# Issuing the last two groups of expert weights behind the first gate rows, on the queue of SyncE

## Chip, cores and metric

One core of a Trainium2 chip runs the whole kernel. The metric is the device time of one launch in microseconds (us). Before the change the median of three runs is 439.18 us (437.38 to 439.7).

## What is computed

One post-layernorm decoder layer over four sequences of 256 tokens with 256 features, in fp32:

```python
x = _layernorm(x + _L0_attn_ref(x, ...), axis=-1)          # 16 heads, 4 key heads, D = 128, window of 128
x = _layernorm(x + _L0_xattn_ref(x, ctx_1024, ...), axis=-1)
x = _layernorm(x + _L0_ffn_ref(x, ...), axis=-1)           # 2 shared and 16 routed experts of width 176
...
h = relu(einsum('td,ndf->ntf', flat, shared_w1) + shared_b1[:, None, :])
out = flat + einsum('ntf,nfd->td', h, shared_w2) + shared_b2.sum(0)
scores = sigmoid(flat @ centroids.T) + bias                # the best 4 of 16, normalised: gating
for each routed expert: rout += (relu(flat @ w1 + b1) @ w2 + b2) * gating[:, expert, None]
```

The change touches only how the weights of the feed-forward part reach the core.

## The kernel before

It is written engine by engine: five programs, each in its own fixed order, that meet in semaphores. First four turns of attention, one for each sequence; then the feed-forward part. The feed-forward part takes the 18 experts as one matrix of F = 3168 hidden rows, cut into NC = 25 chunks of 128 rows (the last has 96). Tokens are taken in two halves of 512, so the loop has NI = 50 steps: step i is chunk c = i mod 25 of half i // 25.

For each chunk:

- `split(c)` on ScalarE (lines 919 and 920) rounds the raw weights `w1_raw` and `w2_raw` of the chunk into a high part (`w_early` for c < 9, `w_late` from 9 on). It waits first for the load semaphore `ld_w[g]` of the chunk's weight group g. `split_low(c)` on GpSimd (lines 1466 and 1469) makes the low part `w_lo`. Both only in the first half.
- `up(i)` on TensorE multiplies by w1 into one of three banks, `relu(i)` on ScalarE (line 927) makes `hid`, `gate(i)` on VectorE (line 1109) multiplies it by `gate_rows`, `hid_high(i)` on ScalarE (line 939) and `hid_low(i)` on VectorE (line 1096) split it, and `down(i)` on TensorE multiplies by w2 into the sum.
- `gate_rows` has three buffers. They are filled by `load_gates(i)` on SyncE: a DMA for each expert in the chunk, which reads the expert's row of 512 gates from `gates_d` in DRAM once for each partition. Chunks 0 and 1 belong to the shared experts and are not gated (UNGATED = 2). `store_gates(h)` writes the gates of half h to `gates_d` first.

Weight groups, by chunk: group 0 has chunks 0 and 1, group 1 has 2 to 7, group 2 has 8 to 15, group 3 has 16 to 24.

Orders that matter here. TensorE runs `up(i + 3)` and then `down(i)` in step i, and in step 4 two slots of the last sequence's cross attention (line 719) after `down(4)`. VectorE runs in step i `gate(i)`, then `hid_low(i - 1)`, then other work (in step 5 the copy of `x1T`, line 1188). ScalarE runs in step i `relu(i)`, `hid_high(i - 1)`, `split(i + 3)`. `hid` has two buffers, so `relu(i)` waits for `hid_low(i - 2)`.

SyncE issues all the DMAs, one after the other, on one queue: the loads of the attention, the weight loads from line 568 on once the last sequence's projections are done, `store_gates(0)` (line 588), then `load_gates` for chunks 2, 3 and 4, and from chunk 5 on one `load_gates(i)` behind each wait for `gated` (the count of finished `gate` operations) of three chunks earlier. A wait on SyncE holds all that is behind it.

Of the kernel before, what the change touches and what calls it, by code (L numbers as in the profile page):

```python
# [42 lines left out]
NS, NR, KR, FF = 2, 16, 4, 176  # L43
NE = NS + NR
F = NE * FF
NC = -(-F // P)
LAST = F - (NC - 1) * P
# [167 lines left out]
def gate_parts(i):  # L215

    c = i % NC
    parts, row, end = [], max(c * P, NS * FF), c * P + rows_of(i)
    while row < end:
        expert = row // FF  # L220
        stop = min(end, (expert + 1) * FF)
        parts.append((expert - NS, row - c * P, stop - c * P))
        row = stop
    return parts
# [34 lines left out]
def decoder_layer(nc, x, ctx_in, wq, wk, wv, wo, xwq, xbq, xwk, xbk, sw1, sb1, sw2, sb2,  # L259
                  rw1, rb1, rw2, rb2, cent, gbias, cos_c, sin_c, mask_c, ident_c, out, gates_d):  # L260
    es = ExitStack()
    with es:
        def sb(name, shape, dt=F32, where=es):
            return where.enter_context(nc.sbuf_tensor(name, shape, dt))

        def sem(name):
            return es.enter_context(nc.semaphore(name))
# [104 lines left out]
        w2_raw = sb("w2_raw", [P, NC, C], F32, raw)  # L372
# [38 lines left out]
        ld_ctx, ld_small, ld_w = sem("ld_ctx"), sem("ld_small"), [sem(f"ld_w{g}") for g in range(4)]  # L411
# [59 lines left out]
        def w_group(c):  # L471
            return [g for g, (_, _, a, z) in enumerate(W_GROUPS) if a <= c < z][0]
# [27 lines left out]
        def _(sp):  # L500
# [58 lines left out]
            r2 = rw2.rearrange("e f c -> (e f) c")  # L559
            full, part = SF // P, SF % P  # L560
            first = P - part
            row_of = lambda c: first + (c - full - 1) * P

            def load_w1(g):
                a, z = W_GROUPS[g][0:2]
                src, a0 = (s1, 0) if a < NS else (r1, NS)
                for k in range(KC):
                    sp.dma_start(w1_v[:, k, a:z], src[:, k, a - a0:z - a0]).then_inc(ld_w[g], 16)

            def load_w2(g, a, z):  # L570
                sp.dma_start(w2_raw[:, a:z, :], r2[row_of(a):row_of(z)].rearrange("(n p) c -> p n c", p=P)).then_inc(ld_w[g], 16)
# [4 lines left out]
            sp.dma_start(w2_raw[0:part, full, :], s2[full * P:SF]).then_inc(ld_w[1], 16)  # L576
            sp.dma_start(w2_raw[part:P, full, :], r2[0:first]).then_inc(ld_w[1], 16)
            load_w2(1, full + 1, 8)
            load_w1(2)
            load_w2(2, 8, 16)  # L580
            load_w1(3)
            load_w2(3, 16, NC - 1)
            sp.dma_start(w2_raw[0:LAST, NC - 1, :], r2[row_of(NC - 1):NR * FF]).then_inc(ld_w[3], 16)

            def store_gates(h):

# [4 lines left out]
            def load_gates(i):  # L591

                for expert, a, z in gate_parts(i):
                    sp.dma_start(gate_rows[a:z, i % 3, :],
                                 gates_d[i // NC, expert:expert + 1, :].broadcast_to((z - a, HALF))).then_inc(ld_gates[i % 3], 16)
# [10 lines left out]
            sp.wait_ge(turned, head_count(B - 1, H - 1))  # L606
            for i in range(UNGATED, UNGATED + 3):
                load_gates(i)

            for i in range(UNGATED + 3, NC):  # L610
                sp.wait_ge(gated, gate_count(i - 3))
# [483 lines left out]
        def _(e):  # L1095
# [141 lines left out]
            def residual(b, _):  # L1237
                e.wait_ge(attn_done, b + 1)
                if not (isinstance(b, int) and b == 0):
                    e.wait_ge(projected, slot_count(b - 1, "y"))  # L1240
                    e.wait_ge(kept, b)
                nc.vector.tensor_tensor(xln[:], attn_bank[:].rearrange("p (t c) -> p t c", t=TT),
                                        res[:, bass.ds(b * TT, TT), :], ALU.add).then_inc(res_done, 1)
# [199 lines left out]
        def _(e):  # L1443
# [28 lines left out]
            def keep(b, _):  # L1472

                e.wait_ge(ln_done, 2 * b + 2)
                e.sem_inc(pool_passed, 1)
                nc.gpsimd.tensor_copy(res[:, bass.ds(b * TT, TT), :], xln[:]).then_inc(kept, 1)
# [90 lines left out]
```

## Time and profile before

| | |
|---|---|
| median of 3 runs | 439.18 us |
| the profiled execution | 439.18 us, its span 437.4 us |
| TensorE busy | 403.0 us, 92% of the span |
| VectorE, ScalarE, GpSimd busy | 310.1, 257.1, 181.4 us |
| weights of groups 0 to 3 issued | 247.48 to 264.06 us |
| feed-forward loop | from about 281 us to the end |

The page of the profile has the busy times, the span in 40 slices, the chain of work that ended last and the DMA issues. The other views are answers of the trace: the waits of an engine, the instructions in order of time, and busy time, granted clock and DMA rate of any stretch. All times in them are microseconds from the start of the span.

### The profile page before, as it was taken

Reading aid. Unit: us, or ns where it says so; the run is one execution under the profiler, and the core shown is the slowest. Engines: PE = TensorE matmul, PEld = TensorE weight load, DVE = VectorE, ACT = ScalarE, POOL = GpSimd, SP = SyncE. Lnnn points to the kernel's source line nnn. Section 1 sums busy time; section 2 is a strip of 40 time slices with the busy share of each in tenths; the row PEclk is TensorE's granted clock in tenths of the full one; section 3 lists DMA queues with packets and bytes.
Section 4 is the critical chain, followed back from the end, with each engine's and each line's share of the span. In section 5 each row is a group of like instructions: output and inputs, shape, how many; then the busy total and the mean of one; then the engine's idle time right before and its main releaser. Section 6 shows DMA issues by size and latency. Waiting matters only on the chain.

```text
span 437.4 us, 8612 instructions
## 1 busy us (share of the span) xinstructions
PE 403.0 (92%) x2609; PEld 359.1 (82%) x2609; DVE 310.1 (71%) x865; ACT 257.1 (59%) x649; POOL 181.4 (41%) x314
## 2 busy tenths in 40 slices
PE   3976999999998999889999889999999999999994
PEld 2665788898887999779988879888999888899984
DVE  1595999788997797987888976595747436644444
ACT  3457978676655685656767555554646644444441
POOL 0053556455554653664555554586836400000000
PEclk9996999999999999999999998999989999999997
DMA  7611150000000000000000296132222212343311
GB/s 214 228 49 49 48 169 1 25 2 1 1 2 25 0 0 0 0 0 0 0 0 0 71 339 186 58 96 72 85 64 89 81 52 73 97 120 98 96 44 48
DMA packets 24359, 28.28 MB, mean 65 GB/s; under 512 B 2385, under 2 KB 16874, under 8 KB 24330
## 3 DMA queue, kind: packets, MB, share of 16 engines
q1 hardware_dynamic: 24330, 27.92, 20.5%
q8 instruction: 15, 0.25, 0.2%
q14 instruction: 14, 0.11, 0.1%
HBM read 26.80 MB, written 1.11 MB: 64 GB/s over the span
## 4 chain that ended last, share of the span: by engine, by line
PE 70%; DVE 14%; issue 8%; POOL 3%; ACT 2%; DMA 1%; SPq 1%; DVEq 0%; POOLq 0%; ACTq 0%
PE bank L630 19%; PE bank L631 18%; PE bank L632 18%; PE bank L747 4%; PE bank L756 3%; PE bank L746 2%; PE bank L719 2%; DVE by_cos L1207 1%; PE bank L819 1%; DVE by_sin L1208 1%; DVE pT_lo L1096 1%; DVE scores L1218 1%; PE bank L713 1%; DVE xln L1275 1%; POOL factor L1494 1%
## 5 line engine op out<-in xcount | busy, mean ns | idle before, releaser
L927 ACT ACTIVATE hid<-bank,b_cols 128x512 f32<-128x512 f32 (+1 forms) x50 | 34.4, 687 | 71.2 <-PE bank L632 63.9
L1109 DVE TENSOR_TENSOR hid<-hid,gate_rows 128x512 f32<-128x512 f32 (+2 forms) x46 | 33.1, 721 | 55.8 <-ACT hid L927 55.6
L1459 POOL TENSOR_SCALAR nprobs<-probs,rsums 128x128 f32<-128x128 f32 x64 | 24.0, 374 | 92.4 <-DVE rsums L1225 79.7
L631 PE MATMUL bank<-w_lo,hid_hi 128*128 128x256 f32 (+1 forms) x200 | 56.7, 283 | 0.0
L1451 POOL TENSOR_TENSOR queryT<-by_cos,by_sin 128x512 f32<-128x512 f32 x32 | 42.5, 1328 | 29.5 <-DVE by_sin L1208 28.5
L975 ACT COPY swapped<-bank 64x512 f32<-64x512 f32 x40 | 23.3, 582 | 33.4 <-PE bank L632 33.2
L1096 DVE TENSOR_TENSOR hid_lo<-hid,hid_hi 128x512 fp32r<-128x512 f32 (+1 forms) x50 | 37.4, 747 | 5.6 <-ACT hid_hi L939 5.5
L630 PE MATMUL bank<-xT_hi,wq_hi 128*128 128x256 f32 x128 | 38.4, 300 | 1.7 <-issue 1.2
L631 PEld LDWEIGHTS bank<-w_lo,hid_hi 128*128 128x128 f32 (+1 forms) x200 | 38.3, 191 | 2.1
L632 PE MATMUL bank<-x2T_hi,w_lo 128*128 128x512 f32 (+1 forms) x100 | 39.6, 396 | 0.0
L982 ACT ACTIVATE probs<-scores,ntop 128x128 f32<-128x128 f32 x64 | 25.8, 403 | 22.3 <-DVE ntop L1221 21.6
L747 PE MATMUL bank<-keyT,queryT 128*128 128x256 f32 x128 | 38.7, 384 | 0.0
L630 PE MATMUL bank<-wo_hi,oT_hi 128*128 128x256 f32 x128 | 37.9, 296 | 0.0
L1460 POOL TENSOR_SCALAR nprobs<-probs,rsums 128x256 f32<-128x256 f32 x64 | 37.1, 580 | 0.0
L1096 DVE TENSOR_TENSOR pT_lo<-bank,pT_hi 128x384 fp32r<-128x384 f32 x64 | 34.6, 541 | 3.0 <-ACT pT_hi L989 3.0
L631 PE MATMUL bank<-wo_lo,oT_hi 128*128 128x256 f32 x128 | 36.6, 286 | 0.0
L632 PE MATMUL bank<-wo_hi,oT_lo 128*128 128x256 f32 x128 | 36.5, 285 | 0.0
L630 PE MATMUL bank<-w_late,hid_hi 128*128 128x256 f32 (+1 forms) x128 | 36.3, 283 | 0.0
L632 PE MATMUL bank<-w_late,hid_lo 128*128 128x256 f32 (+1 forms) x128 | 36.2, 283 | 0.0
L632 PE MATMUL bank<-xT_hi,wq_lo 128*128 128x256 f32 x128 | 36.1, 282 | 0.0
L631 PE MATMUL bank<-xT_lo,wq_hi 128*128 128x256 f32 x128 | 36.1, 282 | 0.0
L1207 DVE TENSOR_TENSOR by_cos<-bank,cos_t 128x512 f32<-128x512 f32 x40 | 27.6, 691 | 9.2 <-ACT swapped L976 8.9
(174 smaller groups left out, 1290.9 us busy)
## 6 DMA issues: line engine op xcount, KB each, us to landing
gate_rows<-gates_d SPq DMA_DIRECT2D x16, 256.0 KB, 3.1
w_raw<-in_L_ffn_routed_w SPq DMA_DIRECT2D x4, 528.0 KB, 8.2
stage<-in_L_attn_q_kernel SPq DMA_DIRECT2D x4, 512.0 KB, 6.5
stage<-in_L_attn_out_kernel SPq DMA_DIRECT2D x4, 512.0 KB, 3.6
w_raw<-in_L_ffn_routed_w SPq DMA_DIRECT2D x2, 1024.0 KB, 9.4
gate_rows<-gates_d SPq DMA_DIRECT2D x8, 224.0 KB, 2.9
gate_rows<-gates_d SPq DMA_DIRECT2D x8, 192.0 KB, 2.8
gate_rows<-gates_d SPq DMA_DIRECT2D x8, 160.0 KB, 2.6
```

Source lines behind the costliest of these rows:

```text
L630: nc.tensor.matmul(o, sh, mh, start=first, stop=False, **kw)
L631: nc.tensor.matmul(o, sh, ml, start=False, stop=False, **kw)
L632: return nc.tensor.matmul(o, sl, mh, start=False, stop=last, **kw)
L747: nc.tensor.matmul(o[:, W:3 * W], q[:, W:2 * W], keyT[:, h // G, :], start=True, stop=True).then_inc(scored, 1)
L927: nc.scalar.activation(hid[0:n, i % 2, :], z_bank[i % 3][0:n, :], ACT.Relu, bias=b1_cols[0:n, i % NC:i % NC + 1]).then_inc(relu_done, 1)
L982: nc.scalar.activation(probs[:, w, 0:W], scores[:, u, 0:W], ACT.Exp, bias=ntop[:, u, 0:1], scale=SCALE, accum_out=psums[:, w, 0:1])
L1096: low = lambda o, full, hi: nc.vector.tensor_tensor(o, full, hi.bitcast(F32), ALU.subtract)
L1109: nc.vector.tensor_tensor(hid[rows, i % 2, :], hid[rows, i % 2, :], gate_rows[rows, i % 3, :], ALU.mult).then_inc(gated, 1)
L1207: nc.vector.tensor_tensor(by_cos[:, r % 2, :], o[:], cos_t[:], ALU.mult).then_inc(emptied, 1)
L1451: nc.gpsimd.tensor_tensor(o.rearrange("p a t -> p (a t)"), by_cos[:, r % 2, :], by_sin[:, r % 2, :], ALU.add).then_inc(rope_add, 1)
L1459: nc.gpsimd.tensor_scalar(nprobs[:, u, 0:W], probs[:, u, 0:W], rsums[:, u, 0:1], 1.0, ALU.mult, ALU.mult)
L1460: nc.gpsimd.tensor_scalar(nprobs[:, u, W:3 * W], probs[:, u, W:3 * W], rsums[:, u, 1:2], 1.0, ALU.mult, ALU.mult).then_inc(norm_done, 1)
```

## The change

The five statements that issue the loads of weight groups 2 and 3 (seven DMAs) move down in SyncE's program: from ahead of `store_gates(0)` to behind the gate rows of chunks 2, 3 and 4. Nothing else is changed.

```diff
             load_w2(1, full + 1, 8)
-            load_w1(2)
-            load_w2(2, 8, 16)
-            load_w1(3)
-            load_w2(3, 16, NC - 1)
-            sp.dma_start(w2_raw[0:LAST, NC - 1, :], r2[row_of(NC - 1):NR * FF]).then_inc(ld_w[3], 16)
...
             sp.wait_ge(turned, head_count(B - 1, H - 1))
             for i in range(UNGATED, UNGATED + 3):
                 load_gates(i)
+            load_w1(2)
+            load_w2(2, 8, 16)
+            load_w1(3)
+            load_w2(3, 16, NC - 1)
+            sp.dma_start(w2_raw[0:LAST, NC - 1, :], r2[row_of(NC - 1):NR * FF]).then_inc(ld_w[3], 16)
 
             for i in range(UNGATED + 3, NC):
                 sp.wait_ge(gated, gate_count(i - 3))
                 load_gates(i)
```

On the queue of SyncE, from the last load of group 1 to the gate rows of chunk 6, the program before has this order. `w_raw` stands for both raw weight tiles, and the shapes are partitions first, in elements of 4 bytes; `gate_rows` 64x512 twice is chunk 5:

```order
L571 DMA w_raw<-in_L_ffn_routed_w 128x5x256
L568 DMA w_raw<-in_L_ffn_routed_w 128x6x176 x2
L571 DMA w_raw<-in_L_ffn_routed_w 128x8x256
L568 DMA w_raw<-in_L_ffn_routed_w 128x6x176 x2
L571 DMA w_raw<-in_L_ffn_routed_w 128x8x256
L583 DMA w_raw<-in_L_ffn_routed_w 96x256
L588 DMA gates_d<-gatesT 16x512 [waits gatesT_done]
L594 DMA gate_rows<-gates_d 32x512 [waits turned,gates_out]
L594 DMA gate_rows<-gates_d 128x512
L594 DMA gate_rows<-gates_d 16x512
L594 DMA gate_rows<-gates_d 112x512
L594 DMA gate_rows<-gates_d 64x512 [waits gated]
```

The changed program has, over the same stretch of SyncE's queue:

```order
L571 DMA w_raw<-in_L_ffn_routed_w 128x5x256
L583 DMA gates_d<-gatesT 16x512 [waits gatesT_done]
L589 DMA gate_rows<-gates_d 32x512 [waits turned,gates_out]
L589 DMA gate_rows<-gates_d 128x512
L589 DMA gate_rows<-gates_d 16x512
L589 DMA gate_rows<-gates_d 112x512
L568 DMA w_raw<-in_L_ffn_routed_w 128x6x176 x2
L571 DMA w_raw<-in_L_ffn_routed_w 128x8x256
L568 DMA w_raw<-in_L_ffn_routed_w 128x6x176 x2
L571 DMA w_raw<-in_L_ffn_routed_w 128x8x256
L608 DMA w_raw<-in_L_ffn_routed_w 96x256
L589 DMA gate_rows<-gates_d 64x512 [waits gated]
```

The seven weight loads now stand between the gate rows of chunk 4 and those of chunk 5. The other four engines have the same instructions in the same order in both.

## Rows read from the trace of the kernel before

**Rows 1.** The page, part 1: busy time of each engine.

```profile
PE 403.0 (92%) x2609; PEld 359.1 (82%) x2609; DVE 310.1 (71%) x865; ACT 257.1 (59%) x649; POOL 181.4 (41%) x314
```

**Rows 2.** Waits of TensorE, 262 to 437: total, times, longest (us).

```profile
PE bank L630 <- DVE pT_lo L1096: 0.8, 1, 0.8
PE bank L713 <- DVE xln L1275: 0.5, 1, 0.5
PE bank L630 <- DVE bank L1122: 0.3, 1, 0.3
```

**Rows 3.** SyncE's queue in order of time: start, length, line, DMA.

```profile
247.48 0.89 SPq L568 DMA_DIRECT2D w_raw<-in_L_ffn_shared_w  x2
...
251.57 1.73 SPq L568 DMA_DIRECT2D w_raw<-in_L_ffn_routed_w  x2
...
259.57 2.13 SPq L571 DMA_DIRECT2D w_raw<-in_L_ffn_routed_w  x1
261.75 2.31 SPq L583 DMA_DIRECT2D w_raw<-in_L_ffn_routed_w  x1
275.96 0.33 SPq L588 DMA_DIRECT2D gates_d<-gatesT  x1
```

**Rows 4.** The same: gate rows of chunks 2 to 4, then of 5.

```profile
277.54 1.71 SPq L594 DMA_DIRECT2D gate_rows<-gates_d  x4
...
284.11 1.16 SPq L594 DMA_DIRECT2D gate_rows<-gates_d  x2
```

**Rows 5.** Issues at 259.57, 261.75, 284.11: size of each, us to landing.

```profile
w_raw<-in_L_ffn_routed_w SPq DMA_DIRECT2D x1, 1024.0 KB, 9.1
...
w_raw<-in_L_ffn_routed_w SPq DMA_DIRECT2D x1, 96.0 KB, 7.8
...
gate_rows<-gates_d SPq DMA_DIRECT2D x2, 128.0 KB, 2.9
```

**Rows 6.** Stretches: length, busy by engine, clock, DMA share, GB/s.

```profile
248.00:249.00 1.00, 1.00 (x11) 1.00 (x10) 0.72 (x5) 0.96 (x3) 0.92 (x3) 1.00 0.41 68
...
255.00:268.00 13.00, 12.17 (x81) 11.29 (x80) 8.05 (x36) 7.44 (x23) 5.11 (x12) 0.87 1.12 346
268.00:269.00 1.00, 1.00 (x10) 1.00 (x9) 1.00 (x9) 0.86 (x3) 0.81 (x2) 1.00 0.37 106
...
280.00:281.00 1.00, 1.00 (x10) 0.96 (x9) 0.10 (x1) 0.87 (x3) 1.00 (x2) 1.00 0.79 275
281.00:282.00 1.00, 1.00 (x6) 0.82 (x5) 0.85 (x2) 0.00 (x0) 1.00 (x3) 1.00 0.22 76
```

**Rows 7.** ScalarE in order of time: `split(8)`, then `relu(6)`.

```profile
289.63 0.41 ACT L919 CAST w_early<-w_raw 128x256 fp32r<-128x256 f32 x1
...
292.69 0.69 ACT L927 ACTIVATE hid<-bank,b_cols 128x512 f32<-128x512 f32 x1 [2.35 <-DVE hid_lo L1096]
```

**Rows 8.** VectorE: `gate(4)`, `hid_low(3)`; then `gate(5)`, `hid_low(4)`.

```profile
286.28 0.72 DVE L1109 TENSOR_TENSOR hid<-hid,gate_rows 128x512 f32<-128x512 f32 x1 [0.21 <-ACT hid L927]
286.92 0.68 DVE L1096 TENSOR_TENSOR hid_lo<-hid,hid_hi 128x512 fp32r<-128x512 f32 x1
...
290.23 1.22 DVE L1109 TENSOR_TENSOR hid<-hid,gate_rows 128x512 f32<-128x512 f32 x1
291.37 1.22 DVE L1096 TENSOR_TENSOR hid_lo<-hid,hid_hi 128x512 fp32r<-128x512 f32 x1
```

**Rows 9.** TensorE: first matmul of `down(4)`, then the cross-attention slots.

```profile
295.14 0.28 PE L630 MATMUL bank<-w_early,hid_hi 128*128 128x256 f32 x1
...
296.58 1.89 PE L719 MATMUL bank<-attT,x1T 128*128 128x256 f32 x8
```

**Rows 10.** Stretches of TensorE idleness and of its lower clock, columns as rows 6.

```profile
29.40:31.00 1.60, 0.01 (x1) 0.00 (x0) 1.53 (x7) 0.83 (x5) 0.84 (x1) 1.00 0.00 0
34.50:37.00 2.50, 0.66 (x5) 0.42 (x4) 2.04 (x9) 2.44 (x7) 0.31 (x1) 1.00 0.01 3
...
320.30:323.70 3.40, 3.40 (x12) 2.82 (x12) 0.00 (x0) 0.47 (x2) 0.00 (x0) 0.50 0.05 17
```

## The prediction, made before the changed kernel had run

> **What bounds the kernel now.** I read the busy times first. TensorE is busy for 403.0 of 437.4 us, far ahead of VectorE [rows 1], so the question for any edit is whether TensorE gets a new wait or loses one. I then took the waits of TensorE from 262 us on, the part in which the moved loads are used: three waits, 0.8, 0.5 and 0.3 us, none of them on a DMA or on what a DMA feeds [rows 2]. So from about 290 us on TensorE is the bound without a gap. Two things follow. There is nothing for an earlier arrival of anything to win, and a delay that does reach TensorE there is kept to the end in full, since no later wait absorbs it.
>
> Next I read SyncE's queue in order of time. The weights of all four groups are issued from 247.48 us on, and the last is accepted at 261.75 + 2.31 = 264.06 [rows 3]. `store_gates(0)` is issued at 275.96, which is 12 us later [rows 3]. So the weight loads do not hold the gates up today, and the idea that the gates could start earlier has no room: they wait for `gatesT`, not for the queue.
>
> **Removed: the loads ahead of the gates.** SyncE reaches its wait for `gatesT` some 12 us sooner and waits there for longer. `store_gates(0)` stays at 275.96, and the gate rows of chunks 2 to 4 stay at 277.54 to 279.25 [rows 4]. The term is 0. DMA traffic beside the attention tail, 346 GB/s from 255 to 268 us [rows 6], also goes. Could the compute engines gain from that? Nothing that I read in those 13 us waits for a DMA; I take 0.
>
> **Added: the loads behind the gate rows of chunk 4.** Here I need when the weights land, and when what stands behind them lands.
>
> The bytes. In KB (of 1024) group 2 is 528 + 528 + 1024 = 2080, group 3 is 528 + 528 + 1024 + 96 = 2176. Together 4256 KB, which is 4.36 MB.
>
> The start. The four DMAs of gate rows are issued by 279.25 [rows 4]. In the trace of before the first weight load is issued at 247.48, and in the microsecond from 248 the rate is 68 GB/s, which is 0.2 us of the full rate: data starts near 248.8, 1.3 us after its issue [rows 3, 6]. So the moved weights start moving at 279.3 + 1.3 = 280.6 us. At that time some gate bytes are still to go: 0.4 of the 275 KB moved from 280 to 281 and the 76 KB after, 0.19 MB [rows 6].
>
> The end. At the 346 GB/s that this very stream has while the engines are full [rows 6], 0.19 + 4.36 = 4.55 MB take 13.1 us: the last weight byte moves at about 293.7 us. Group 2 alone (0.19 + 2.13 = 2.32 MB, 6.7 us) is through at 287.3. A landing comes a little after the last byte. In before the bytes end near 268.3 (0.3 us of full rate after 268 [rows 6]), and the last two weight DMAs land at about 259.57 + 9.1 = 268.7 and at 261.75 + 7.8 = 269.55 [rows 3, 5]. The lag is 0.4 to 1.25 us.
>
> Group 2 is then there at 287.7 to 288.5. Its first user, `split(8)`, starts at 289.63 [rows 7]: a cover of 1.1 us or more. If the cover is gone, the cost is still nothing for some microseconds, because `relu(6)` behind it on ScalarE already waits 2.35 us for VectorE [rows 7], and will wait for longer (below). Group 3 lands at about 294.5, and `split(16)` belongs to step 13, some 20 us later. Both terms are 0.
>
> **Moved past: the gate rows of chunk 5.** This is the term that counts. `load_gates(5)` has its two DMAs, issued at 284.11 today and landing in 2.9 us [rows 4, 5], well ahead of `gate(5)` at 290.23 [rows 8]. After the change seven weight loads stand in front of it on SyncE and on the DMA queue. SyncE itself is held: in before the last weight load was accepted 4.2 us before the bytes ended (264.06 against 268.3), so now at about 289.5. The gate rows are queued right behind, and all weight bytes are ahead of them. Their 256 KB move after 293.7 and take 0.76 us at the same rate: 294.5. With the lag of 0.4 to 1.25 us they land at 294.9 to 295.7; I take 295.2, nearer to the 0.4, since the larger lag belongs to the odd load of 96 partitions.
>
> So `gate(5)` starts at about 295.2 instead of 290.23, 5 us late. Who waits? On VectorE, `hid_low(4)` stands behind it, and the copy of `x1T`. On ScalarE, `relu(6)` waits for `hid_low(4)`, then `hid_high(5)` and `split(9)` stand behind. On TensorE, `down(4)` needs `hid_low(4)`. From the start of `gate(4)` to the end of `hid_low(3)` the trace shows 286.28 to 287.60, 1.32 us [rows 8]; the slower pair at 290.23 ran beside GpSimd, which will be idle here for want of `split(9)`. With 0.1 us for the semaphore `down(4)` can start at 295.2 + 1.4 = 296.6. Today it starts at 295.14, and runs without a wait [rows 9]. The cover of 3 to 5 us between `gate(5)` and `down(4)` takes most of the delay, and **1.5 us** remain as idle time of TensorE.
>
> Is more late after that? Chunk 6 and 7 rows follow on the queue 0.7 us apart, each ahead of its gate. From `hid_low(4)` at 296.5 on, `relu(6)` (0.69 [rows 7]), `gate(6)` and `hid_low(5)` (0.72 and 0.68 [rows 8]) come one after the other: `hid_low(5)` is ready at 298.6. TensorE first has `down(4)` (1.44, from 295.14 to 296.58), the cross-attention slots (1.89 [rows 9]) and `up(8)`, which has half as many matmuls of twice the columns and so about 1.4: `down(5)` comes at 296.6 + 4.7 = 301.3, covered by 2.7 us. The rows of chunk 8 are issued when `gate(5)` is done, near 296, and land by 299.3, with their gate at about 302. One stall, paid once.
>
> The sum: 437.4 + 1.5 = 438.9 us of span, plus the 1.8 us between span and time in the profiled execution (439.18, which is also the median): **440.7 us**.
>
> The bounds of the term: with the weights' mean rate over their whole time (6.49 MB from 248.8 to 268.3, 333 GB/s), a start at 281.3 after all gate bytes and the larger lag, the stall is 2.9 us. With 360 GB/s and the small lag it is 0.6.
>
> The Trainium skill, DMA: Bandwidth & Descriptors, section Rules for kernel authors, says to issue a DMA early and wait for it late, so that its fixed cost is hidden; this change does the opposite for 4.36 MB. The same page, section Measured (HBM→SBUF, 128 partitions, SWDGE, issued from GpSimd), has 425 GB/s for a very large transfer. By that figure, as an estimate, the weights would be through 2.4 us sooner and the stall would be gone; this case's trace has 346 GB/s.
>
> **Rivals.**
>
> 1. *No stall.* The gate rows of chunk 5 land before 293.7. That would need the stream to run 1.5 us faster than the trace shows, or small transfers to be served beside large ones of the same queue. Against it: in before the landings of the weight loads come in the order of issue. For it: only 1.5 us separate the two. Time 439.2. Chance 0.14. The Trainium skill, DMA: Bandwidth & Descriptors, section Queues, rings and completion order, says that completions of one issuing engine need not come in order, since a DMA may run on fewer than 16 engines; the rows of chunk 5 have 64 partitions each and no run here shows on how many engines.
>
> 2. *The stall also costs clock.* TensorE falls to the lower level, 1.2 GHz (0.50 in the rows), for 3.4 us from 320.3 on [rows 10], for as long between 255 and 268 us (a mean of 0.87 over 13 us [rows 6]), and a third time after the idle stretches from 34.5 to 37.0, in which it was busy for 0.66 of 2.5 us [rows 10]. An idle stretch of 1.6 us at 29.4 was followed by none [rows 10]. A stall of 1.5 us is like the latter, one of 2.5 us like the former. If the clock falls, 3.4 us at half speed cost 1.7 us more: 442.4 us. Chance 0.17. This one is slower by more than the limit, and decides from a stall of about 2 us on.
>
> 3. *A longer stall.* SyncE is held longer than I think, or the gate rows of chunk 6 and 7 are late as well, so that `down(5)` stalls too: 3 us or more, 442.5 to 443. Chance 0.09.
>
> 4. *Faster.* The traffic of 346 GB/s did slow the attention tail or help to bring on the low clock between 255 and 268 [rows 6]. Undone, that would give up to 1.7 us, more than the stall takes: 439.0 or a little less. The operations there are no longer than elsewhere. Chance 0.05.
>
> **How the numbers follow.** My own case has the remaining 0.55. About 0.5% (2.2 us) is what a measurement of this kernel can tell from no change, and the forecast of +1.5 us lies inside that. Slower by more than 2.2 us: rivals 2 and 3 (0.26), and the upper end of my case (0.11). Faster by more than 2.2 us: 0.03. The rest, 0.60, is the same. The range reaches from 438.8, rival 1 with a little spread, to 442.8, rival 2 and the beginning of rival 3.
>
> **What would show it.** Right: in the trace after, the gate rows of chunk 5 are issued near 289.5 and `gate(5)` on VectorE starts near 295.2, with idle time before it that ends with a DMA; `down(4)` has a wait of about 1.5 us; all else up to 290 us is unmoved, and from `down(4)` on everything is shifted by the same amount. Wrong: weights for `split(8)` arriving after 289.6 with TensorE waiting for chunk 8; the gate rows landing before 293; a new stretch at the lower clock near 297; or a second wait of TensorE behind `down(4)`.

## The result, and the profile after

The changed kernel takes 446.22 us (median, 445.24 to 446.9), the kernel before 439.27 us in the same comparison: a ratio of 1.0162, with a 95% interval of 1.013 to 1.0195. It is slower by 7 us, where 1.5 us were forecast. The range ended at 442.8, so it did not hold the time. Traces are of one execution each; where a number is called a median, it is of several.

The waits of TensorE from 262 us to the end, in the changed kernel (total, times, longest, in us), beside [rows 2]:

```profile
PE bank L630 <- DVE hid_lo L1096: 5.5, 1, 5.5
PE bank L630 <- DVE pT_lo L1096: 0.8, 1, 0.8
PE bank L713 <- DVE xln L1275: 0.5, 1, 0.5
PE bank L630 <- DVE bank L1122: 0.3, 1, 0.3
```

There is one new wait, and it is the one that was forecast: `down(4)` waits for `hid_low(4)`. It is 5.5 us long instead of 1.5. Where it comes from is in the chain of work that ended last, in order of time (start, length, what):

```profile
286.37 2.90 SPq L571
...
289.31 2.37 SPq L608
...
291.72 0.53 SPq L589
...
292.29 7.17 DMA gate_rows<-gates_d
...
299.56 0.51 DVE hid L1109
...
300.17 0.70 DVE hid_lo L1096
...
301.00 0.55 PE bank L630
```

SyncE is held by the weight loads until 291.68. It then issues the two DMAs of chunk 5, and the second takes 7.17 us to land. Before, such a DMA took 2.9 us [rows 5]. VectorE, in order of time, which answers to [rows 8]:

```profile
286.48 0.73 DVE L1109 TENSOR_TENSOR hid<-hid,gate_rows 128x512 f32<-128x512 f32 x1 [0.21 <-ACT hid L927]
...
299.56 0.69 DVE L1109 TENSOR_TENSOR hid<-hid,gate_rows 128x512 f32<-128x512 f32 x1 [9.04 <-DMA gate_rows<-gates_d]
300.17 0.68 DVE L1096 TENSOR_TENSOR hid_lo<-hid,hid_hi 128x512 fp32r<-128x512 f32 x1
```

`gate(4)` is in its old place (0.2 us later, as all is from early on). `gate(5)` starts at 299.56 instead of 290.23. On ScalarE `split(8)` also waited for its weights, without harm:

```profile
290.59 0.41 ACT L919 CAST w_early<-w_raw 128x256 fp32r<-128x256 f32 x1 [0.65 <-DMA w_raw<-in_L_ffn_routed_w]
...
300.95 0.69 ACT L927 ACTIVATE hid<-bank,b_cols 128x512 f32<-128x512 f32 x1 [9.64 <-DVE hid_lo L1096]
```

Stretches of the changed kernel (columns as in [rows 6]: length, busy time by engine, granted clock, DMA share, GB/s):

```profile
255.00:268.00 13.00, 12.17 (x81) 11.33 (x80) 8.15 (x34) 7.45 (x23) 5.10 (x12) 0.87 0.05 16
279.00:283.00 4.00, 4.00 (x28) 3.64 (x27) 1.97 (x6) 2.59 (x7) 3.98 (x6) 1.00 0.82 202
283.00:294.00 11.00, 10.12 (x67) 8.95 (x66) 6.67 (x13) 5.11 (x12) 8.67 (x18) 1.00 1.11 351
294.00:296.00 2.00, 1.52 (x8) 0.91 (x6) 0.00 (x0) 0.00 (x0) 0.00 (x0) 1.00 1.10 235
296.00:299.00 3.00, 0.00 (x0) 0.00 (x0) 0.00 (x0) 0.00 (x0) 0.00 (x0) 1.00 0.77 180
299.00:300.00 1.00, 0.00 (x0) 0.00 (x0) 0.44 (x1) 0.00 (x0) 0.00 (x0) 0.98 0.07 27
300.00:306.80 6.80, 5.80 (x21) 5.21 (x21) 5.23 (x8) 3.61 (x8) 3.60 (x4) 0.50 0.30 104
316.00:440.00 124.00, 122.36 (x792) 110.61 (x790) 66.77 (x130) 59.35 (x113) 23.92 (x27) 1.00 0.26 79
```

Two things are to be seen here. The stream does run at 351 GB/s, but only from 283 to 294. In the four microseconds ahead it has 202. In the six behind, where the end of the weights and the gate rows of chunks 5 to 7 move, it has 235, then 180, then 27, with the DMA engines as busy as ever at first (share 1.10). And behind the stall TensorE runs at 1.2 GHz (0.50) for 6.8 us, while the stretch of 3.4 us at that level near 320 [rows 10] is gone: from 316 on the clock is 1.00.

The two spans differ by 444.5 - 437.4 = 7.1 us. The stall is 5.5. In the low stretch TensorE is busy for 5.8 us, half of which is lost: 2.9. The one that is gone had cost 1.7. All work before the stall is 0.2 later. 5.5 + 2.9 - 1.7 + 0.2 = 6.9 us. That the stretch near 320 is gone because of the stall is not shown: in the kernel before it begins with TensorE busy for 4.30 of the 4.30 us ahead of it, and some kernels with a stall below still have one there.

### The profile page after: what moved, and what is told of

It reads as the page before. It is cut to its first block, busy times and chain, and to the rows that moved or that the text cites. A ratio compares the mean times of both kernels' runs of the same rounds, so it can differ in the third digit from the quotient of the medians.

```text
span 444.5 us, 8612 instructions
## 1 busy us (share of the span) xinstructions
PE 404.6 (91%) x2609; PEld 360.2 (81%) x2609; DVE 309.3 (70%) x865; ACT 257.4 (58%) x649; POOL 181.0 (41%) x314
## 4 chain that ended last, share of the span: by engine, by line
PE 67%; DVE 14%; issue 7%; SPq 4%; DMA 3%; POOL 2%; ACT 2%; DVEq 0%; POOLq 0%; ACTq 0%
PE bank L630 18%; PE bank L631 17%; PE bank L632 17%; PE bank L747 4%; PE bank L756 3%; PE bank L719 2%; PE bank L746 2%; DMA gate_rows<-gates_d 2%; DVE by_cos L1207 1%; PE bank L819 1%; DVE by_sin L1208 1%; DVE pT_lo L1096 1%; SPq L568 1%; DVE scores L1218 1%; PE bank L713 1%
```

## The experiments

Ten kernels were run. Ratios are to the kernel before, with 95% intervals. The position of the gates' first issue differs by up to 2.3 us between the traces, so a start of `gate(5)` is also given as aligned, moved so that the first gate rows are issued at 277.70 as in the changed kernel.

**Is the wait alone enough?** Two kernels keep all weights early and only hold chunk 5's rows back, until `up(6)` is done (`z_done` at 7, as in the diff) or `up(7)` (at 8).

```diff
             for i in range(UNGATED + 3, NC):
                 sp.wait_ge(gated, gate_count(i - 3))
+                if i == UNGATED + 3:
+                    sp.wait_ge(z_done, 7)
                 load_gates(i)
```

> The kernel before, with one wait added: SyncE holds the gate rows of chunk 5 until up(6) on TensorE is done. All weights are issued early, so no weight traffic is in the way. In the trace of before up(6) ends near 292.4, so the two DMAs are issued near 292.4 and 292.9 and land by about 295.9 (2.9 us). Theory A, a late gate(5) costs exactly the idle time of TensorE ahead of down(4): gate(5) at 295.9, down(4) at 297.3, a stall of 2.1 us, time +2.1 us. Theory B, an idle stretch of this size also brings on the lower clock: the same and 1.7 us more, +3.8 us. Theory C, the stall is won back later: +0.5 us or less.

> The same with the gate rows of chunk 5 held until up(7) is done, which ends at about 295.2 in before. The rows land near 298.7, gate(5) starts there, down(4) at 300.1: a stall of 4.9 us with no weight traffic at all. Theory A, the wait alone makes the loss of the changed kernel: TensorE idles 4.9 us, the clock is low for some 3.4 to 7 us behind it as in the changed kernel, and the low stretch near 320 is gone as there; time +5.5 to +6.5 us. Theory B, the weight traffic in the loop costs something of its own: the stall alone gives +4.9 us or less and the clock behind it stays high.

Measured with 7: 441.32 us, ratio 1.0078 (1.0044 to 1.0113). TensorE has a new wait of 2.2 us, and behind it a low stretch:

```profile
PE bank L632 <- DVE hid_lo L1098: 2.2, 1, 2.2
...
297.60:301.00 3.40, 3.40 (x12) 2.77 (x10) 2.59 (x3) 2.16 (x6) 2.88 (x4) 0.51 0.30 102
```

Measured with 8: 446.42 us, ratio 1.0187 (1.0132 to 1.0241). The new wait of TensorE, `gate(5)`, and the stretch behind the stall:

```profile
PE bank L632 <- DVE hid_lo L1098: 5.2, 1, 5.2
...
299.24 0.69 DVE L1111 TENSOR_TENSOR hid<-hid,gate_rows 128x512 f32<-128x512 f32 x1 [8.75 <-DMA gate_rows<-gates_d]
```

```profile
300.20:303.60 3.40, 2.92 (x13) 2.95 (x14) 2.37 (x5) 2.67 (x6) 1.40 (x2) 0.50 0.37 122
```

So a late `gate(5)` with no weight traffic in the loop is enough for a loss of the size of the changed kernel's; no further cost of the traffic can be seen. With 8, theory A held in the stall (5.2 us against 4.9) and in the low clock behind it. It missed in two things. The low stretch near 320 did not go (there is one from 327.5 on), and the time came out higher than 5.5 to 6.5 us: 8.5 us at the median, with an interval of 5.8 to 10.6.

With 7 the low stretch of theory B is in the trace, but the time cannot tell A from B: 3.4 us more at the median, with an interval of 1.9 to 4.9 that holds both forecasts. Nor is the low stretch a net loss in this trace, which has no such stretch near 262 or 320, where the kernel before has one each. Its span is 438.6 us against 437.4.

**How much may stand in front?** Group 2 stays early, group 3 moves.

Against the kernel before:

```diff
             load_w2(2, 8, 16)
-            load_w1(3)
-            load_w2(3, 16, NC - 1)
-            sp.dma_start(w2_raw[0:LAST, NC - 1, :], r2[row_of(NC - 1):NR * FF]).then_inc(ld_w[3], 16)
...
             for i in range(UNGATED, UNGATED + 3):
                 load_gates(i)
+            load_w1(3)
+            load_w2(3, 16, NC - 1)
+            sp.dma_start(w2_raw[0:LAST, NC - 1, :], r2[row_of(NC - 1):NR * FF]).then_inc(ld_w[3], 16)
```

> Only the four DMAs of group 3 move behind the gate rows of chunk 4 (2176 KB); group 2 stays early. Theory A, a queue that moves 346 GB/s to its end and then 0.76 us for the rows of chunk 5: the weights end near 287.5 and the rows land near 288.8. Theory B, what the changed kernel showed (rows that land some 5 us after the bulk of the weights, as engines finish unevenly and packets of the gate rows are slow): they land near 292.5. In both gate(5) is in time for down(4) at 295.14, so TensorE has no new wait and the time is that of before within 0.5 us; the start of gate(5) tells the theories apart.

Measured: 439.36 us, ratio 1.0024 (0.9996 to 1.0052), no new wait of TensorE.

```profile
292.19 0.89 DVE L1109 TENSOR_TENSOR hid<-hid,gate_rows 128x512 f32<-128x512 f32 x1 [2.32 <-DMA gate_rows<-gates_d]
293.00 0.68 DVE L1096 TENSOR_TENSOR hid_lo<-hid,hid_hi 128x512 fp32r<-128x512 f32 x1
```

`gate(5)` waits 2.32 us for its rows and is still in time. It starts at 292.19 (293.1 aligned), as theory B had it; by the arithmetic of the prediction it would have been 288.8. So the prediction's way of counting is off by some 4 us with half the weights too: the error does not grow with the bytes, so it lies at the ends of the stream.

**What makes the tail of 5 us?** Four changes to the changed kernel.

```diff
             for i in range(UNGATED + 3, NC):
                 sp.wait_ge(gated, gate_count(i - 3))
+                if i == 6:
+                    sp.wait_ge(ld_gates[5 % 3], gates_loaded(5))
                 load_gates(i)
```

> The changed kernel, but SyncE waits until the gate rows of chunk 5 have landed before it issues those of chunk 6. Theory A, the rows of chunks 6 and 7 ride on the same 16 DMA engines and slow those of chunk 5: alone they land at about 297.5 instead of 299.5, the stall falls from 5.5 to about 3.5 us and the time by about 2 us, less what chunk 6 then loses. Theory B, chunk 5 waits for the DMA engine that is last with its share of the weights: it lands at 299 to 299.6 as before, and chunk 6, issued only then, adds a second wait: the time rises by 1 to 3 us.

Measured: 444.16 us, ratio 1.0162 (1.0109 to 1.0214).

```profile
296.68 0.69 DVE L1111 TENSOR_TENSOR hid<-hid,gate_rows 128x512 f32<-128x512 f32 x1 [7.83 <-DMA gate_rows<-gates_d]
```

Aligned 298.3, 1.3 us earlier than in the changed kernel; the stall is 4.3 us. Theory A in its sign, with less than its 2 us, and by this one trace: the ratio cannot be told from that of the changed kernel, which is also 1.0162. `gate(6)` then waited 1.5 us for its rows, but behind `down(4)` that was covered.

```diff
+            other = rw1.rearrange("e k f -> (e k f)").rearrange("(n c) -> n c", c=HALF)
             for i in range(UNGATED + 3, NC):
                 sp.wait_ge(gated, gate_count(i - 3))
+                if i in (5, 6, 7):
+                    for _, a, z in gate_parts(i):
+                        sp.dma_start(gate_rows[a:z, i % 3, :], other[(i - 5) * P + a:(i - 5) * P + z, :]).then_inc(ld_gates[i % 3], 16)
+                    continue
                 load_gates(i)
```

> The changed kernel, but the gate rows of chunks 5, 6 and 7 are read from 384 different rows of 2 KB of the routed weights in DRAM instead of one row of gates for each expert, so the gating of these three chunks is left out (other numbers take its place). Bytes, DMAs and order are the same. Theory A, many DMA engines that read one and the same 2 KB slow each other: in the changed kernel a packet of 2048 bytes took 137 ns beside 87 ns on a quiet queue, and the last packets of the weights were slowed too. With different rows the tail of 5 us between the bulk of the weights and the landing of chunk 5 shrinks to 2 to 3 us, gate(5) starts 2 us or more earlier, the stall of TensorE falls from 5.5 to about 3.5 us or less, and the time by some 2 us. Theory B, the tail is the uneven end of the weights on the 16 engines, whatever comes behind: gate(5), the stall and the time stay as in the changed kernel within 0.7 us.

Measured: 446.6 us, ratio 1.0169 (1.0122 to 1.0216), stall 5.0 us, `gate(5)` at 298.80 (299.1 aligned). Theory B: that all the partitions read one row of gates is not the cause.

In the next one `gates_loaded` also counts one DMA for each of the chunks 5, 6 and 7.

```diff
             for i in range(UNGATED + 3, NC):
                 sp.wait_ge(gated, gate_count(i - 3))
+                if i in (5, 6, 7):
+                    own = gate_parts(i)[0][0]
+                    sp.dma_start(gate_rows[:, i % 3, :],
+                                 gates_d[0, own:own + 1, :].broadcast_to((P, HALF))).then_inc(ld_gates[i % 3], 16)
+                    continue
                 load_gates(i)
```

> The changed kernel, but the gate rows of chunks 5, 6 and 7 are one DMA of 128 partitions each (from the first expert of the chunk, so the gates of the second expert in chunks 5 and 6 are left out) instead of 64+64, 112+16 and 128. The bytes are the same. Theory A, the slow packets of gate rows (137 ns instead of 87) come from DMAs that write only part of the partitions, so that several DMA engines meet at the same ones: with 128 partitions they take 85 to 100 ns, the rows of chunk 5 land 1.5 us or more earlier than in the changed kernel and the stall falls from 5.5 to 4 us or less, with the time down by 1.5 us or more. Theory B, the shape has no part in it: packets of 130 ns or more beside the end of the weights, stall 5 to 5.5 us, time unchanged within 0.7 us.

Measured: 443.7 us, ratio 1.0126 (1.0083 to 1.0169).

```profile
296.31 0.69 DVE L1114 TENSOR_TENSOR hid<-hid,gate_rows 128x512 f32<-128x512 f32 x1 [7.24 <-DMA gate_rows<-gates_d]
```

Aligned 297.8, 1.8 us earlier; the stall is 3.7 us. That is what theory A forecast, but it is one trace, the intervals of the two ratios overlap (the changed kernel has 1.013 to 1.0195), and the run has three DMAs in place of five, so shape and count are not told apart. From the packet records of the traces, number and mean time of the packets of 2048 bytes, which are those of the gate rows:

```
changed kernel         294 to 298       309 packets  145 ns
different rows         294 to 297.5     324          146
chunk 5 alone          292 to 295.5     121          140
128 partitions         293 to 296       346           98
after a drained queue  298 to 301       296           93
held until up(6)       292 to 296       351           93
held until up(7)       294 to 299.5     238          128
kernel before          278 to 282       288           93
kernel before          286 to 288       173          154
kernel before          288 to 290       167           89
drained queue, early   279.4 to 281.1   130          165
```

The last four rows have no weight packet in them, and yet they reach from 89 to 165 ns. The slow one of the drained queue falls where chunk 3 moves, which is a single DMA of 128 partitions; it landed in 3.9 us, against 3.4 in the kernel before. So a packet can be slow without weights beside it and in a DMA of 128 partitions. That the shape made the difference between 145 and 98 ns is not shown.

The Trainium skill, DMA: Bandwidth & Descriptors, section Rules for kernel authors, advises one transfer over 128 partitions in place of two to disjoint halves, since both halves go over the same engines. The run here leans that way (443.7 against 446.22 us at the medians) and does not decide it.

```diff
+            sp.wait_ge(ld_w[3], 16 * W_LOADS[3])
             for i in range(UNGATED + 3, NC):
```

> The changed kernel, but SyncE waits until all of group 3 has landed before it issues the gate rows of chunk 5. Theory A, the weights alone would end evenly as they do in the kernel before (one us from full rate to nothing), near 294.5, and it is the gate rows mixed into their end that make both slow: here the weights land by 295, the rows are issued then and land 2.9 us later, so gate(5) starts at 298 to 298.5, earlier than the 299.56 of the changed kernel although it was issued 3 us later; time down by 0.5 to 1.5 us. Theory B, one DMA engine is 3 to 4 us behind with its weights in any case: they land near 298, gate(5) starts near 301 and the time rises by 1.5 us or more.

Measured: 447.27 us, ratio 1.0196 (1.0161 to 1.0231), stall 6.0 us. The rows were issued at 296.80, once the last weights had landed, and `gate(5)` began at 300.42 (300.1 aligned). The end of the weights, with nothing behind them:

```profile
292.00:294.00 2.00, 2.00 (x15) 1.82 (x14) 0.00 (x0) 0.00 (x0) 1.52 (x3) 1.00 1.09 347
294.00:295.00 1.00, 1.00 (x8) 0.87 (x7) 0.00 (x0) 0.00 (x0) 0.00 (x0) 1.00 0.90 276
295.00:296.00 1.00, 0.84 (x4) 0.36 (x2) 0.00 (x0) 0.00 (x0) 0.00 (x0) 1.00 0.15 48
296.00:297.00 1.00, 0.00 (x0) 0.00 (x0) 0.00 (x0) 0.00 (x0) 0.00 (x0) 1.00 0.02 6
```

Neither theory is right: full rate ends near 295, as A said, but the last packets take until 296.3, so the landing is near 296.8, midway to B. Chunk 5 then took only 3.6 us from issue to `gate(5)` with the same 64 + 64 partitions, at 93 ns a packet. So waiting for an empty queue cost just 0.5 us against standing in it from 291.7 on.

**Is it the queue or the engines?** ScalarE issues chunks 5 to 7 on its own queue; SyncE skips them. Once with the weights late and once, as a control, in the kernel before.

```diff
                 nc.scalar.copy(hid_hi[0:n, i % 3, :], hid[0:n, i % 2, :]).then_inc(hid_hi_done, 1)
+                if i in (2, 3, 4):
+                    for expert, a, z in gate_parts(i + 3):
+                        nc.scalar.dma_start(gate_rows[a:z, i % 3, :],
+                                            gates_d[0, expert:expert + 1, :].broadcast_to((z - a, HALF))).then_inc(ld_gates[i % 3], 16)
```

> The changed kernel, but ScalarE issues the gate rows of chunks 5, 6 and 7 on its own DMA queue, each behind hid_high of three chunks earlier. The weights stay on SyncE's queue. Theory A, chunk 5 is late because it stands behind the weights in one queue: on the other queue it is issued near 284.8, shares the DMA engines with the weights and lands by 290 to 291, ahead of need, no new wait at down(4); the time is that of before plus 0 to 1 us for five DMA issues on ScalarE. Theory B, the 16 DMA engines are simply full until 294, whatever the queue: gate(5) comes at 296 or later and the stall is 1.5 to 5.5 us.

> Control for the run with ScalarE's queue: the kernel before, with the gate rows of chunks 5, 6 and 7 issued by ScalarE, no weights in flight. If the five issues (about 0.6 us each) fit in the idle time of ScalarE ahead of relu, which is 1 us or more a step, the time is that of before within 0.5 us; if not, TensorE gets a new wait behind relu and the time rises by up to 2 us.

Measured with late weights: 439.53 us, ratio 0.9992 (0.9967 to 1.0016). The control: ratio 1.0001 (0.9973 to 1.0028).

```profile
q1 hardware_dynamic: 2456, 2.02, 86.2%
q10 hardware_dynamic: 319, 0.52, 24.4%
...
gate_rows<-gates_d ACTq DMA_DIRECT2D x2, 128.0 KB, 6.8
...
282.91 1.15 ACTq L944 DMA_DIRECT2D gate_rows<-gates_d  x2
...
290.67 1.29 DVE L1115 TENSOR_TENSOR hid<-hid,gate_rows 128x512 f32<-128x512 f32 x1 [1.25 <-DMA gate_rows<-gates_d]
```

Theory A for the first, and the first case of the control. All 4.36 MB move as in the changed kernel, on the same DMA engines, and nothing is lost: the rows land by 290.6, although they took 6.8 us for it instead of 2.9 [rows 5].

Two things are changed at once here, and the run does not part them. The rows are on another queue, and they are issued at 282.91, where in the changed kernel SyncE came to them only at 291.72. They did not go ahead of everything: their packets begin near 287, when 2.24 MB of weights have moved. From there on the two queues share the engines, and the rows pass a load of 528 KB whose issue had begun at 282.63: it landed 12.1 us later, near 294.7.

The Trainium skill, DMA: Bandwidth & Descriptors, section Issuing engines are not separate DMA queues, says that DMAs from all issuing engines run on the same 16 DMA engines and interleave, and that issuing from several only saves the time of issue. The trace agrees with the sharing: from 283 to 291 us SyncE's queue (q1) moved 2.02 MB and ScalarE's (q10) 0.52 MB. The time of issue that was saved is not small here, 8.8 us, as SyncE was held by the weight loads for that long; the kernel was 7 us faster for it.

**Can weights be late at no cost on one queue?** The kernel before, with group 3 in five pieces of at most 528 KB between the later gate rows (and `W_LOADS` for group 3 at 5).

```diff
                 load_gates(i)
+                if i == 7:
+                    sp.dma_start(w1_v[:, 0, 12:18], r1[:, 0, 10:16]).then_inc(ld_w[3], 16)
+                if i == 8:
+                    sp.dma_start(w1_v[:, 1, 12:18], r1[:, 1, 10:16]).then_inc(ld_w[3], 16)
+                if i == 9:
+                    sp.dma_start(w2_raw[:, 16:20, :], r2[row_of(16):row_of(20)].rearrange("(n p) c -> p n c", p=P)).then_inc(ld_w[3], 16)
+                if i == 10:
+                    sp.dma_start(w2_raw[:, 20:NC - 1, :], r2[row_of(20):row_of(NC - 1)].rearrange("(n p) c -> p n c", p=P)).then_inc(ld_w[3], 16)
+                    sp.dma_start(w2_raw[0:LAST, NC - 1, :], r2[row_of(NC - 1):NR * FF]).then_inc(ld_w[3], 16)
```

> Group 2 stays early; group 3 is cut into five DMAs that are issued one at a time behind the gate rows of chunks 7, 8, 9 and 10. Theory A, a late load is harmless as long as what stands behind it on the queue has slack: 528 KB is 1.5 us of the queue, each gate row has 3 us or more to spare, group 3 is there by about 302 and is first used about 317. No new wait of TensorE, time as before within 0.5 us, with 4.36 - 2.13 = 2.2 MB issued inside the loop. Theory B, weight traffic of any size beside the loop costs time through slow gate rows: a wait at down(5) to down(8) of 1 us or more.

Measured: 439.19 us, ratio 0.9992 (0.9961 to 1.0022), no new wait. Theory A. But the run with group 3 in one go had no new wait either, so that the cutting is of use is not shown, and all 4.36 MB in pieces were not tried. No version was clearly faster than the kernel before.

## Why the prediction was wrong

- *What bounds the kernel, and no gain from earlier gates*: right. `store_gates(0)` was issued at 276.13, and the attention tail is the same (its clock too, 0.87 from 255 to 268, with 16 GB/s of DMA traffic in it in place of 346). That speaks against rival 4.
- *Where the cost falls*: right. Chunk 5's rows behind the weights, `gate(5)`, `hid_low(4)`, one wait of TensorE at `down(4)`, no second wait of TensorE behind it.
- *Group 2 arrives under a cover of 1.1 us*: wrong in size, right in effect. It landed near 290.5, 2 us later than worked out, and `split(8)` waited 0.65 us; `relu(6)` behind it waited anyway.
- **The step that failed is the landing of chunk 5's rows: 295.2 us in the sum, 299.5 in the trace.** It made the stall 5.5 us instead of 1.5, which is 4.0 of the 5.5 us between the forecast and the median. All three parts of the stream were counted at its best rate. (a) The start: from 279 to 283 the rate was 202 GB/s, where data was taken to flow at 346 from 280.6 on. That is about 1 us. (b) The end: the last weights landed near 296.4 (aligned, in the drained kernel), where 294.5 was said, 1.9 us later, (a) among them. (c) The rows themselves: from the weights' landing to their own, 0.7 us was charged, for 256 KB at 346 GB/s. From 296.4 to 299.5 it is some 3 us, with chunks 6 and 7 in the mix. The profile of before gave warning that the rate of such rows is no constant. At 280 to 281 it reads 275 GB/s at a share of 0.79 [rows 6], which makes 348 for a full share, but where chunks 5 and 6 move, without any weights, it reads 177 GB/s at a share of 0.84, which makes 211:

```profile
286.00:288.00 2.00, 1.87 (x11) 1.70 (x12) 1.79 (x4) 1.36 (x4) 1.50 (x5) 1.00 0.84 177
```

  The lag taken from the weights' own end (0.4 to 1.25 us) was likewise from one kind of DMA, and the upper bound of the stall used one rate for all three parts. Bounds from one row move together, and so were too narrow. (That bound is given as 2.9 us; its own terms make 2.7.) Why the packets of the rows are slow at one time and not at another stays open.
- *The second miss, the clock.* The sum had no term for it; rival 2 had it at 1.7 us and a chance of 0.17. The changed kernel lost 2.9 us in the low stretch and 1.2 net of the one that is gone. The stalls measured here, 2.2 to 6.0 us in seven kernels (the changed one among them), all had a low stretch begin in them or within 2 us behind; the kernel before and the four without a stall have none between 295 and 310. What it costs in all is less sure: from 290 us to the last matmul, the traces with stalls of 2.2 and 3.7 us have 3.4 us of low clock, as the kernel before has, and the five with longer ones 6.8.
- *Rival 3, a longer stall*, had SyncE held for longer than thought, and so it was, until 291.7 instead of 289.5; but its price of 3 us was also too small.
- *Rival 1, no stall*: false here. With the rows on ScalarE's queue and issued 8.8 us earlier there was none.

## What to carry to other kernels

A DMA that is moved on a queue is priced by what stands behind it, not by its own user: both weight groups came in time, or without harm, and the small rows behind them cost 7 us. Work out the arrival of such a row from the start-up, the rate of its own kind of transfer and the uneven end of the stream, each from rows of its own, and take the slowest row that the profile has for the upper bound. Add the low clock when the stall is as long as those measured here: with 2.2 us and more it followed each time. Two arrangements cost nothing that the runs can tell: the urgent transfers issued by another engine on its own queue, and only one of the two weight groups moved, in one go or in pieces.

## What was not expected of the hardware

- Packets of 2048 bytes of the gate rows took from 89 to 165 ns in the mean of a microsecond or two, on a queue without weights as well: in the kernel before 93, then 154, then 89 ns within 12 us. That they read different rows of DRAM made no difference beside the end of the weights (146 ns against 145). What makes them slow stays open.
- The end of a saturated queue is ragged: in the changed kernel the rate fell from 351 GB/s at 294, and weight packets were still being started up to 297.9. With nothing behind them the last ones ran until 296.3.
- Low stretches of the clock come without a stall too. In the kernel before, the one from 320.3 on begins with TensorE busy for all of the 4.3 us ahead of it. Times of the kernel before lie near 436.3, 437.8 and 439.4 us, steps of about 1.6, which is about what one stretch of 3.4 us at half the clock costs. Its profile has two such stretches between 255 us and the last matmul (span 437.4); that of the kernel with only group 3 moved, which has no new wait, has one (span 435.4). That this makes up most of the width of the intervals above is likely and not shown.
